# Axial attention: transposed scores by groups of four heads, and probability-value products with the probabilities as weights

### What is the reference?

```python
def _masa(x, mask_h, mask_w, ...):
    q = x @ q_w + q_b
    k = (x @ k_w + k_b) * SCALE
    v = x @ v_w + v_b
    lepe = _dwconv(v, lepe_w, lepe_b)
    qh, kh, vh = (t.reshape(b, h, w, NH, KD) for t in (q, k, v))
    attn_w = softmax(einsum('bhqnd,bhknd->bhnqk', qh, kh) + mask_w)
    vw = einsum('bhnqk,bhknd->bhnqd', attn_w, vh)
    attn_h = softmax(einsum('bqwnd,bkwnd->bwnqk', qh, kh) + mask_h)
    out = einsum('bwnqk,bknwd->bqwnd', attn_h, vw)
    return (out.reshape(b, h, w, NH * KD) + lepe) @ out_w + out_b
x = x + _dwconv(x, pos_w, pos_b)
x = x + _masa(_layernorm(x), ...)
x = x + gelu(_layernorm(x) @ fc1_w + fc1_b) @ fc2_w + fc2_b
```

### What does the change do?

`scores_t` takes four heads at a time: the weights `k4` hold, for 32 rows of four heads, k_hi twice and k_lo twice, and the queries (q_hi and q_lo) of those heads stand on both halves of the partitions, so one product of 224 columns does what two of 448 columns did for these heads. The layout of the weights follows (`ordered`), and each head's queries go out by two transfers instead of one. `products` takes the probabilities as weights and streams the 18 columns of values, straight into the layout that `normalise` reads, in one of two banks; `take_products`, `turn_products`, the tile `pvt` and its bank are gone. The projections alternate between two banks in every image. The diff is cut to its core.

```diff
-                return t[0:n, at:at + C].rearrange("p (d s) -> p d s", d=KD)
-            a = src[0:n, 0:C].rearrange("p (s d) -> p d s", d=KD)
+                return t[0:n, at:at + C].rearrange("p (e d g) -> p e d g", e=2, d=KD)
+            a = src[0:n, 0:C].rearrange("p (e g d) -> p e d g", e=2, d=KD)
...
-        k_hi2 = [sb(f"k_hi2{w}", [128, UW], BF16) for w in range(2)]
-        k_lo2 = [sb(f"k_lo2{w}", [128, UW], BF16) for w in range(2)]
+        k4 = [sb(f"k4{w}", [128, 2, UW], BF16) for w in range(2)]
...
-        pvt_ps = al.ps("pvt_ps", [128, 2, 256], F32)
-        pv_ps = al.ps("pv_ps", [128, 8 * 128], F32)
-        pj = [al.ps("pj", [128, 512], F32)[:, :], pv_ps[:, 512:1024]]
+        pv_ps = [al.ps(f"pv_ps{u}", [128, 512], F32) for u in range(2)]
+        pj = [al.ps(f"pj{u}", [128, 512], F32)[:, :] for u in range(2)]
...
         def bank(i, which):
 
-            return pj[which if i.rows and i.at == 0 else 0]
-
-        def head_rows(t, width, s, n, col):
+            return pj[which]
+
+        def strided_rows(t, width, start, n, col):
 
             return bass.AP(tensor=t[(slice(None),) * len(t.shape)].tensor,
-                           offset=s * width + col, ap=[[NH * width, n], [1, UW]])
+                           offset=start * width + col, ap=[[4 * width, n], [1, UW]])
...
             for s in heads:
-                eng.dma_start(head_rows(kx[w], KX_ROW[w], s, KD, s * UW), head_rows(qk_hi[w], UW, C + s, KD, 0)).then_inc(s_in[w], 16)
+                row = 32 * (s // 4) + s % 4
+                eng.dma_start(strided_rows(kx[w], KX_ROW[w], row, KD, s * UW),
+                              strided_rows(qk_hi[w], UW, C + row, KD, 0)).then_inc(s_in[w], 16)
...
-            wait(eng, hq_in[w], unit_count(i, 32))
+            wait(eng, hq_in[w], unit_count(i, 64))
             wait(eng, st_done, cnt(i, 2 * w + 1, 7, 7 - 28))
             for s in heads:
-                eng.dma_start(head_rows(qx[w], QX_ROW[w], s, 2 * KD, s * UW),
-                              head_rows(q_hilo[w], UW, s, 2 * KD, 0)).then_inc(s_in[w], 16)
+                for y in range(2):
+                    eng.dma_start(strided_rows(qx[w], QX_ROW[w], 64 * y + s % 4, 2 * KD, s * UW),
+                                  strided_rows(q_hilo[w], UW, 64 * (s // 4) + s % 4, 2 * KD, 0)).then_inc(s_in[w], 16)
...
-                sp.dma_start(q_hilo[w][0:C, :], qk_hi[w][0:C, :]).then_inc(hq_in[w], 16)
-                sp.dma_start(q_hilo[w][C:2 * C, :], qk_lo[w][0:C, :]).then_inc(hq_in[w], 16)
-
-            def keys_twice(i, w):
+                wait(sp, qx_in[w], unit_count(i, 32 * len(Q_SP), -32 * len(Q_SP)))
+                wait(sp, qx_in_sw[w], unit_count(i, 32 * len(Q_POOL), -32 * len(Q_POOL)))
+                for e in range(2):
+                    for y, t in enumerate((qk_hi[w], qk_lo[w])):
+                        at = 64 * e + 32 * y
+                        sp.dma_start(q_hilo[w][at:at + 32, :], t[32 * e:32 * e + 32, :]).then_inc(hq_in[w], 16)
+
+            def keys_by_four(i, w):
 
                 wait(sp, qk_low, cnt(i, 2 * w + 1, 2, 2))
                 wait(sp, st_done, cnt(i, 2 * w + 1, 7, 7 - 28))
-                for y in range(2):
-                    sp.dma_start(k_hi2[w][C * y:C * y + C, :], qk_hi[w][C:2 * C, :]).then_inc(k2_in[w], 16)
-                    sp.dma_start(k_lo2[w][C * y:C * y + C, :], qk_lo[w][C:2 * C, :]).then_inc(k2_in[w], 16)
+                for e in range(2):
+                    for y, t in enumerate((qk_hi[w], qk_hi[w], qk_lo[w], qk_lo[w])):
+                        at = C + 32 * e
+                        sp.dma_start(k4[w][32 * y:32 * y + 32, e, :], t[at:at + 32, :]).then_inc(k4_in[w], 16)
...
-                pool.memset(pvt[:, :, :, :].rearrange("p n h q -> p (n h q)"), 1.0).then_inc(pvt_clear, 1)
...
-                    wait(pe, qk_low, cnt(i, v, 2, th))
+                    wait(pe, qk_low, cnt(i, v, 2, th - 1))
...
-                for n, k in enumerate((k_hi2[w], k_lo2[w])):
+                for e in range(2):
+                    four = slice(4 * e, 4 * e + 4)
                     for r in range(2):
                         ln = line_of(v, r, j)
-                        ins = pe.matmul(out[64 * r:64 * r + L].rearrange("p (s q) -> p s q", q=L),
-                                        k[:, L * ln:L * ln + L], q[:, :, ln, :], start=False, stop=n == 1)
+                        ins = pe.matmul(out[64 * r:64 * r + L].rearrange("p (s q) -> p s q", q=L)[:, four, :],
+                                        k4[w][:, e, L * ln:L * ln + L], q[:, four, ln, :], start=False, stop=e == 1)
                 ins.then_inc(st_done, 1)
 
             def products(g):
 
                 wait(pe, exp_done, 2 * g + 2)
-                wait(pe, pvt_out, g)
                 for n in (2 * g, 2 * g + 1):
                     i, v, j = place(n)
                     if j == 0:
                         wait(pe, vx_done, cnt(i, v, 4, 4))
-                    for h in range(2):
-                        for a in range(4):
+                        wait(pe, norm_done, cnt(i, v, 1, -1))
+                        if n < 2 * 7:
+                            pe.wait_ge(pv_clear, v + 1)
+                    for a in range(4):
+                        for h in range(2):
                             at = VW * j + 36 * a + 18 * h
-                            ins = pe.matmul(pvt_ps[32 * a:32 * a + 18, n % 2, 64 * h:64 * h + L], vx[v][:, at:at + 18],
-                                            prob[n % 4][:, 4 * h + a, :], start=True, stop=True)
+                            ins = pe.matmul(pv_ps[v % 2][64 * h:64 * h + L, 18 * (4 * j + a):18 * (4 * j + a) + 18],
+                                            prob[n % 4][:, 4 * h + a, :], vx[v][:, at:at + 18], start=True, stop=True)
                 ins.then_inc(pv_done, 1)
-
-            def turn_products(i, v):
-
-                wait(pe, pvt_out, groups(pair(i, v, PAIRS)))
-                wait(pe, norm_done, cnt(i, v, 1, 0))
-                if is_first(i, v):
-                    pe.wait_ge(v_sb, 4)
-                for j in range(PAIRS):
-                    ins = pe.transpose(pv_ps[0:120, 128 * j:128 * j + 128],
-                                       pvt[:, pair(i, v, j) % PVT, :, :].rearrange("p h q -> p (h q)")[:, 0:120],
-                                       ident[:, :])
-                ins.then_inc(sel_done, 1)
...
-                    if j == TURN_AT and not is_first(i, v):
-                        turn_products(*chunk(i, v, -1))
...
-            def take_products(g):
-
-                n = 2 * g
-                act.wait_ge(pv_done, g + 1)
-                if n + 1 >= PVT:
-                    act.wait_ge(sel_done, (n + 1 - PVT) // PAIRS + 1)
-                act.activation(pvt[:, n % PVT:n % PVT + 2, :, 0:L],
-                               pvt_ps[:, :, 0:128].rearrange("p n (h q) -> p n h q", q=64)[:, :, :, 0:L],
-                               ACT.Copy).then_inc(pvt_out, 1)
...
-                wait(dve, sel_done, cnt(i, v, 1, 1))
-                got = pv_ps[0:120, 0:PAIRS * 128].rearrange("p (n k) -> p n k", k=32)[:, :, 0:18]
+                wait(dve, pv_done, groups(pair(i, v, PAIRS)))
+                got = pv_ps[u][0:120, 0:PAIRS * 72].rearrange("p (n k) -> p n k", k=18)
...
+                    dve.memset(pv_ps[v][:, :], 1.0).then_inc(pv_clear, 1)
```

More of the change, by code:

```diff
@@ L30 @@
 PW = VW // 2
-PVT = 10
 KXW = NH * UW
@@ L593, in attention_phase @@
         prob = [sb(f"prob{t}", [128, NH, L], F32) for t in range(3)] + [setup.mask_f[0]]
-        pvt = sb("pvt", [128, PVT, 2, 64], F32)
         rec = [sb(f"rec{u}", [128, PAIRS * NH], F32) for u in range(2)]
@@ L609, in attention_phase @@
         kmask_in, kmask_put = setup.kmask_in, [sem(f"kmask_put{w}") for w in range(2)]
-        pvt_clear = sem("pvt_clear")
+        pv_clear = sem("pv_clear")
         mvt_set = [sem(f"mvt_set{u}") for u in range(2)]
@@ L619, in attention_phase @@
         hq_in = [sem(f"hq_in{w}") for w in range(2)]
-        k2_in = [sem(f"k2_in{w}") for w in range(2)]
+        k4_in = [sem(f"k4_in{w}") for w in range(2)]
         mx_first = sem("mx_first")
@@ L626, in attention_phase @@
         st_done, pv_done = sem("st_done"), sem("pv_done")
-        pvt_out, sel_done = sem("pvt_out"), sem("sel_done")
         qk_high, qk_low, exp_done = sem("qk_high"), sem("qk_low"), sem("exp_done")
@@ L731, in attention_phase @@
         VALUES_AT = {1: 0, 4: 1}
-        TURN_AT = 2
         NORMALISE_AT = 3
@@ L838, in queries @@
                 wait(sp, qk_low, cnt(i, 2 * w + 1, 2, 2))
-                wait(sp, qx_in[w], unit_count(i, 16 * len(Q_SP), -16 * len(Q_SP)))
-                wait(sp, qx_in_sw[w], unit_count(i, 16 * len(Q_POOL), -16 * len(Q_POOL)))
-                sp.dma_start(q_hilo[w][0:C, :], qk_hi[w][0:C, :]).then_inc(hq_in[w], 16)
-                sp.dma_start(q_hilo[w][C:2 * C, :], qk_lo[w][0:C, :]).then_inc(hq_in[w], 16)
-            def keys_twice(i, w):
```

(36 more changed lines are left out.)

### What did one profiled run look like?

How to read it: one execution, slowest core, us unless ns; L and a number is a source line. 1 busy time by engine, 2 the same in 40 slices (tenths; PEclk the granted TensorE clock), 3 DMA queues, 4 the chain that set the end, 5 groups by cost and what they waited for, 6 DMA issues and landing times. The chain is left out here.

```text
span 376.6 us, 13022 instructions; the slowest of 8 cores (373.5 to 376.6 us)
## 1 busy us (share of the span) xinstructions
PE 286.9 (76%) x5318; PEld 188.9 (50%) x5318; DVE 251.8 (67%) x470; ACT 246.0 (65%) x466; POOL 168.0 (45%) x229
## 2 busy tenths in 40 slices
PE   2966601557589899888889999999669785777994
PEld 2766601421346555354544555555457775445663
DVE  4949978686546667776886566561269596688721
ACT  5992845488367678875667667666469725367871
POOL 8589888373032321313203141311064991259960
PEclk9998655555689999999999999999955696669999
DMA  3962076305677667756645675631149618001112
GB/s 80 182 137 45 5 158 146 91 21 140 139 154 154 140 128 135 154 108 152 130 106 121 126 161 122 144 58 25 23 100 183 125 30 147 4 0 26 45 44 66
DMA packets 82579, 38.16 MB, mean 101 GB/s; under 512 B 74072, under 2 KB 76440, under 8 KB 82520
## 3 DMA queue, kind: packets, MB, share of 16 engines
q1 hardware_dynamic: 79348, 35.02, 44.9%
q0 software_dynamic: 2496, 2.20, 2.3%
q10 hardware_dynamic: 676, 0.11, 0.2%
HBM read 9.08 MB, written 8.03 MB: 45 GB/s over the span
## 5 line engine op out<-in xcount | busy, mean ns | idle before, releaser
L1238 DVE TENSOR_REDUCE att_mm<-att_s_ps 128x8 bf16<-128x448 f32 x112 | 68.8, 622 | 39.5 <-PE att_s_ps L989 36.1
L1132 ACT ACTIVATE att_prob<-att_st_ps 128x448 f32<-128x448 f32 x84 | 45.1, 542 | 24.9 <-PE att_st_ps L1023 23.8
L782 POOL DMA_DIRECT2D band_lo<-att_mneg x16 | 8.3, 524 | 77.6 <-ACT att_mneg L1120 70.1
L1038 PEld LDWEIGHTS att_pvt_ps<-att_prob,set_vx 128*18 128x18 f32 x1344 | 18.7, 98 | 26.7 <-ACT set_mask_f L1132 10.1
L1038 PE MATMUL att_pvt_ps<-att_prob,set_vx 128*18 128x56 f32 x1344 | 27.7, 216 | 4.9 <-ACT set_mask_f L1132 2.7
L1114 ACT ACTIVATE att_qk_hi<-att_pj,set_bias 128x392 bf16<-128x392 f32 x28 | 16.4, 586 | 20.8 <-PE att_pj L940 20.5
L1219 DVE SCALAR_TENSOR_TENSOR att_qk_lo<-att_pj,set_bias,att_qk_hi 128x392 bf16<-128x392 f32 x28 | 17.4, 622 | 15.7 <-ACT att_qk_hi L1114 15.6
L1146 ACT ACTIVATE set_vx<-att_vf 56x224 f32<-56x224 f32 x64 | 25.8, 404 | 1.2
L940 PE MATMUL att_pj<-xn,set_w 128*64 128x392 bf16 x112 | 17.7, 397 | 11.2 <-DVE att_qk_lo L1219 6.4
L989 PE MATMUL att_s_ps<-band_hi,set_q_unit 120*56 120x448 bf16 x112 | 23.1, 413 | 4.1 <-DVE att_mm L1238 2.2
L989 PE MATMUL att_s_ps<-inputs 120*56 120x448 bf16 x112 | 21.2, 367 | 2.4 <-issue 2.3
(11 more groups left out here) (240 smaller groups left out, 860.9 us busy)
## 6 DMA issues: line engine op xcount, KB each, us to landing
att_k_hi<-att_qk_hi SPq DMA_DIRECT2D x16, 196.0 KB, 3.5
att_k_lo<-att_qk_lo SPq DMA_DIRECT2D x16, 196.0 KB, 4.2
pos_total<-inputs SPq DMA_DIRECT2D x4, 448.0 KB, 7.2
inputs<-in_x SPq DMA_DIRECT2D x16, 105.0 KB, 3.9
inputs<-v_scratch SPq DMA_DIRECT2D x16, 105.0 KB, 3.5
x_scratch<-pos_total SPq DMA_DIRECT2D x16, 98.0 KB
att_q_hilo<-att_qk_hi SPq DMA_DIRECT2D x8, 196.0 KB, 3.2
att_q_hilo<-att_qk_lo SPq DMA_DIRECT2D x8, 196.0 KB, 3.7
```

Of the source, the lines that this page charges most:

```text
L1038: ins = pe.matmul(pvt_ps[32 * a:32 * a + 18, n % 2, 64 * h:64 * h + L], vx[v][:, at:at + 18], prob[n % 4][:, 4 * h + a, :], start=True, st ...
L1132: act.activation(out, src, ACT.Exp).then_inc(exp_done, 1)
L1238: dve.tensor_reduce(mm[v % 2][:, NH * j:NH * j + NH], s_ps[j % 2][:, 0:S8].rearrange("p (s k) -> p s k", k=L), AX.X, ALU.max).then_inc(max ...
```

### How fast was the old version?

| what | value |
|---|---|
| median of 3 runs | 378.32 us (377.63 to 381.54) |
| the profiled execution | 378.46 us, span 376.6 us |
| TensorE busy | 286.9 us (76%) |
| VectorE busy | 251.8 us (67%) |
| ScalarE busy | 246.0 us (65%) |
| GpSimd busy | 168.0 us (45%) |
| DMA | 38.16 MB, mean 101 GB/s |
| line_max, L1238, 112 times | 68.8 us, 622 ns each |
| exps, L1132, first group of 84 | 45.1 us, 542 ns each |
| low part, L1219, 28 times | 17.4 us, 622 ns each |
| take_products, L1154, 56 times | 19.9 us, 355 ns each |

### What was expected?

TensorE was taken to bound the stage; 1.4 us a chunk on its path plus 0.5 from banks, less 0.7 of waits, was taken as 1.1, 17 us over 16 chunks: 378.3 to 361 us, 8 in 10 between 351 and 371.

### What happened to the run time?

Run time went up by 5.4%.

The changed kernel takes 400.25 us, median of four runs (396.59 to 409.49), where the kernel before takes 377.98 us in the same rounds. The ratio is 1.0537, with a 95% interval of 1.0429 to 1.0645.

What follows compares the result with a forecast made beforehand.

Steps and rivals of the forecast that it cites:

- What bounds the stage: In the attention stage, TensorE bounds at 10.0 us a chunk, busy 42.73 of 45 us; VectorE, 8.0 us, sits close below.
- The strongest way to the other side: Queries go out twice; scores wait 0.6 us in each of eight units, other costs eat the gain: 383 us; slower, chance 0.04.
- Standing probabilities and two banks: In products and projections: turns save 0.15 us a pair, products cost 0.14 more, banks save 0.5 us a chunk.
- Shorter scores: In the key passes on TensorE: half the columns with four heads, so 0.19 us a pair goes.
- the term for waits: Before products on TensorE: reached 0.19 us sooner, they wait for the previous pair's exponential every second pair, 0.7 us a chunk.
- The sum: Over the attention's 16 chunks: 1.9 us a chunk saved, part back as waits, leaving 1.1 us, 17 us in all.

### Why was the prediction wrong?

The prediction said 361 us and faster with a chance of 0.90; the kernel took 400.25 us where it had taken 377.98. The main cause is SyncE's queue. The four-head scores need more transfers, 35 instead of 25 in a unit of two chunks, and SyncE issues them one at a time at 0.65 to 0.67 us each on the mean. In the stretch from 105 to 243 us it was issuing for 103.4 of 138 us before (159 transfers) and for 126.9 us after (189). The load of values and the store of results stand behind the key and query transfers in that queue; ScalarE waits up to 7.3 us for the values on the fastest core, its exponentials stand behind, and TensorE waits with it. This was shown from both sides: the kernel before, with nothing changed but its transfers cut in two, ten more a unit on SyncE and four on GpSimd, took 398.59 us, and the changed kernel with eight transfers a unit moved to GpSimd's queue took 378.87 us. Summed the same way, SyncE issues for 127 to 129 of the 138 us in the three kernels that took 398 us and more, and for 103 to 117 us in the five that took 379 us or less. Not separated is whether SyncE's own issuing sets the pace or the hardware queue that it fills.

Step by step:

- **What bounds the stage.** The prediction said TensorE, with VectorE close below. That was read from compute engines alone. SyncE was issuing for 75% of the stretch before the change (103.4 of 138 us), and that engine does not show among the busy shares. The change added ten transfers of 0.67 us, 6.7 us, to each unit's 15 us of issuing (103.4 us over 6.9 units of 20 us), with 5 us of room. The sum is 21.7 us, an estimate from these rows; a unit took 22.3 us. This is the step that failed: the sum had no term for the issuing queue.
- **The strongest way to the other side.** It named the doubled query transfers, but priced them as 0.6 us of waiting for the data of each unit, and its eight issues on GpSimd. What was waited for was mainly not that data: it was the place in SyncE's queue, and the loser was another transfer, the load of values. Four more key transfers and two more stagings on SyncE were not counted at all. Its 383 us was 17 us too low.
- **Standing probabilities and two banks.** 0.15 us a pair saved on turns, 0.14 lost on products and 0.5 us a chunk from the banks were predicted, together 0.57 us a chunk. The products cost 0.42 us a pair, 0.16 more than before, near the 0.40 taken. Made alone, this half gave 371.36 us, and 9.57 us a chunk for 10.03: 0.46 us. The size held. Of its terms, the wait that the banks were to remove was 0.31 us a chunk and went, where 0.5 was taken; turns and products nearly cancel, as forecast, and what gave the rest was not separated.
- **Shorter scores.** The saving of 0.19 us a pair on TensorE is there: the key passes take 0.19 us where they took 0.38. That only 0.7 of 1.33 us a chunk would come back as a wait was too little. With SyncE's transfers back at 25 the scores' half alone took 378.80 us, and the whole change 371.26 us, the same as products and banks without it. With the scores' half alone, TensorE's waits for the exponentials, the maxima and the low parts grew from 10.4 to 20.3 us over 145 us, against 11.6 us less of busy time, and the first normalisation came about 5 us later. So the forecast was also too low with most of the queue's load set aside: 371 us, not 361. Some 3.6 us of that is the first unit, which kept all its transfers in that run (first normalisation at 122.15 us, where products and banks alone have 118.55); the rest, from 361 to about 368 us by this estimate, is the size of the term for waits.
- **The sum.** 1.9 us a chunk less 0.7 of waits is 1.2, not the 1.1 that was taken; over 16 chunks this gives 359 us and changes nothing in the outcome.

The bytes were not the cause, since the cut transfers moved the same 38.18 MB and were as slow. Nor was the float32 weight load of the probabilities, since the kernel with it and without the new scores was faster. The granted clock fell along with it: on the fastest core of the changed kernel it is 0.77 to 0.93 in three stretches from 120 to 265 us, in which TensorE is busy 112 of 145 us, where the kernel before has 1.00 with 133 us busy. How much of the 22 us is due to the clock alone was not measured; the kernel with the cut transfers lost as much with granted clocks of 0.83 to 0.87 over the whole span, near the 0.86 of before.

What stays open, besides, is why the waits of TensorE take nearly all that the scores save: the three engines' waits grew together, and no run took one of them away alone.

### What carries over to other kernels?

Add up the issuing queue like an engine: count the transfers of one period of the loop, multiply by the length of one in the trace, and compare with the period, before a change adds transfers. Look also at what stands behind them in the same queue, as a late load of 98 KB can stop three engines while the DMA engines themselves are only half busy. And when TensorE is at 92% with VectorE at 65% and ScalarE at 70%, work taken off it may come back as waits entirely; half of the change on its own would have shown which half pays.

### What did the runs show of the hardware that was not expected?

- A transfer on SyncE mostly took 0.54 to 0.79 us of its queue, almost without regard to size: 0.54 to 0.63 us for 64 rows of 196 KB, 0.59 to 0.62 for 32 rows of 98 KB, 0.61 to 0.79 for 16 rows and 0.63 for 8. GpSimd took 0.5 us for the same kind.
- The Trainium skill, page "DMA: Bandwidth & Descriptors", section "Issuing engines are not separate DMA queues", says that issuing from several engines only saves the time on the sequencer that starts them, which it calls usually small beside the transfer. Here a key transfer of 98 KB took 2.3 us to land and 0.6 us to issue, and moving eight such issues a unit to another engine was worth 21.4 us (400.25 to 378.87 us). By the Trainium skill, page "Perfetto Trace Analysis", section "DMA Optimizations", balancing over the engines that can issue may help where the issuing engine is the bottleneck; this run agrees.
- Float32 weights of 56 columns with 18 moving columns took 0.85 us for 32 instructions, 27 ns each, where 18 columns of weights with 56 moving took 0.52 us, 16 ns each, at the same number of multiplications. The second form also wrote to four groups of partitions and the first to two (the output rows in the diff), so whether the swap of the operands or this grouping made the difference was not tested.
